# Attention inside a three-stage kernel: logits two tiles ahead, a third buffer of exponentials, and GpSimd's large sums tied to VectorE's maxima

## The diff under test

TensorE's logits run two tiles ahead of the transposes instead of one, and `Ex`, `nmax`, `esum` and `coef` have three buffers in place of two. ScalarE scales tile n+1 and copies `PT` of tile n ahead of the exponentials of tile n+2. The mix stands ahead of the step on TensorE and on VectorE. ScalarE's normalization of a later sequence is cut into halves, over tiles 4 to 7 of a sequence instead of 5 and 6. GpSimd's sums of 128x1024 wait until the first logits of a tile are ready, and VectorE's last statistics move from tile 0 to tile 7. The cuts leave out the renaming of buffers from `n % 2` to `n % 3`.

```diff
-        Ex = sb("Ex", [P, 2, 2, SEQ])
+        Ex = sb("Ex", [P, 3, 2, SEQ])
...
+        def pool_beside(pool, n):
+
+            if n < NT:
+                pool.wait_ge(s_ready[0], n + 1)
...
         def act_ex(act, n, m):
             act.wait_ge(max_done[m], n + 1)
-            if n >= 2:
-                act.wait_ge(pc_done, n - 1)
+            if n >= 3:
+                act.wait_ge(pc_done, n - 2)
                 if m == 1:
-                    act.wait_ge(pt_ready, n - 1)
+                    act.wait_ge(pt_ready, n - 2)
...
             pe_s(pe, 0)
+            pe_s(pe, 1)
             for n in range(NT):
                 b, t = n // TT, n % TT
-                if n + 1 < NT:
-                    pe_s(pe, n + 1)
+                if n + 2 < NT:
+                    pe_s(pe, n + 2)
...
                 pe_pt(pe, n)
                 if t % 2 == 0 and n >= 2:
                     pe_pv(pe, n // 2 - 1)
+                if t % 2 == 1 and n >= 3:
+                    pe_mix(pe, (n - 3) // 2)
                 if b + 1 < BATCH and t < STEPS:
                     pe.wait_ge(pt_done, n + 1)
                     pe_step(pe, b + 1, t)
-                if t % 2 == 1 and n >= 3:
-                    pe_mix(pe, (n - 3) // 2)
...
         def _(act):
...
                 if n + 1 < NT:
-                    act_ex(act, n + 1, 0)
-                    act_ex(act, n + 1, 1)
+                    act_scale(act, n + 1)
                 act_pt(act, n)
-                if n + 1 < NT:
-                    act_scale(act, n + 1)
+                if n + 2 < NT:
+                    act_ex(act, n + 2, 0)
+                    act_ex(act, n + 2, 1)
...
-                if b + 2 < BATCH and t == 5:
-                    act_y(act, b + 2)
-                if b + 2 < BATCH and t == 6:
-                    act_xn(act, b + 2)
+                if b + 2 < BATCH and t in (4, 5):
+                    act_y(act, b + 2, t - 4)
+                if b + 2 < BATCH and t in (6, 7):
+                    act_xn(act, b + 2, t - 6)
...
         def _(dve):
...
                 if n + 1 < NT:
-                    dve_max(dve, n + 1, 0)
-                    dve_max(dve, n + 1, 1)
                     dve_coef(dve, n + 1)
+                if n + 2 < NT:
+                    dve_max(dve, n + 2, 0)
+                    dve_max(dve, n + 2, 1)
+                if n + 1 < NT:
+                    dve_pc(dve, n + 1)
                 if t % 2 == 0 and n >= 2:
                     dve_ct(dve, n // 2 - 1)
-                if n + 1 < NT:
-                    dve_pc(dve, n + 1)
+                if t % 2 == 1 and n >= 3:
+                    dve_o(dve, (n - 3) // 2)
                 if b + 1 < BATCH and t < STEPS:
                     dve_step(dve, b + 1, t)
-                if t % 2 == 1 and n >= 3:
-                    dve_o(dve, (n - 3) // 2)
...
         def _(pool):
...
-            for b in range(BATCH):
-                if b + 2 < BATCH:
-                    pool_sum(pool, b + 2)
+            for n in range(NT):
+                b, t = n // TT, n % TT
+                if b + 2 < BATCH and t == 0:
+                    pool_beside(pool, n + 2)
+                    pool_sum(pool, b + 2)
+                if b + 2 < BATCH and t == 1:
+                    pool_beside(pool, n + 2)
+                    pool_add(pool, b + 2)
...
-                if b >= 1:
+                if b >= 1 and t == 5:
+                    pool_beside(pool, n + 2)
                     pool_x(pool, b - 1)
-                if b + 2 < BATCH:
+                if b + 2 < BATCH and t == 6:
+                    pool_beside(pool, n + 2)
                     pool_xr(pool, b + 2)
```

More of the change, by code:

```diff
@@ L964, in attention_phase @@
         acol = sb("acol", [NL, 1])
-        nmax, esum = sb("nmax", [P, 2, 2]), sb("esum", [P, 2, 2])
-        rec, coef = sb("rec", [P, 2]), sb("coef", [P, 2, 2])
+        nmax, esum = sb("nmax", [P, 3, 2]), sb("esum", [P, 3, 2])
+        rec, coef = sb("rec", [P, 2]), sb("coef", [P, 3, 2])
         ss = sb("ss", [P, 2, TT])
@@ L1020, in pool_sum, with pool_add @@
                                     ALU.add).then_inc(yy_done, 1)
+        def pool_add(pool, b):
             pool.wait_ge(yy_done, b + 1)
             nc.gpsimd.tensor_tensor(x_of(b), x_of(b), yy[:, b % 2, 0, :, :], ALU.add).then_inc(xc_done, 1)
+        def pool_beside(pool, n):
+            if n < NT:
+                pool.wait_ge(s_ready[0], n + 1)
         def dve_st(dve, b):
@@ L1036, in bst_count @@
             if last:
-                return min(BATCH, b + 4) + b + 1
-            return b + 1 if b < 4 else b + 1 + (b - 3)
+                return min(BATCH, b + 5) + b + 1
+            return b + 1 if b < 4 else b + 1 + (b - 4)
         def pool_roots(pool, b):
@@ L1059, in pool_roots, with act_y @@
             nc.gpsimd.tensor_scalar(nmr[:, q, :], tmp[:, :], -1.0, None, ALU.mult).then_inc(roots_done, 1)
-        def act_y(act, b):
-            act.wait_ge(roots_done, b + 1)
-            if b >= 1:
-                act.wait_ge(r1_ready, b)
-                act.wait_ge(xr_done, b)
-            for t in range(TT):
+        def act_y(act, b, h):
+            if h == 0:
+                act.wait_ge(roots_done, b + 1)
+                if b >= 1:
+                    act.wait_ge(r1_ready, b)
+                    act.wait_ge(xr_done, b)
+            for t in range(4 * h, 4 * h + 4):
                 i = nc.scalar.activation(Y[:, t, :], X[:, b * TT + t, :], ACT.Identity,
@@ L1069, in act_y, with act_xn @@
             i.then_inc(y_done, 1)
-        def act_xn(act, b):
-            act.wait_ge(y_done, b + 1)
-            if b >= 1:
+        def act_xn(act, b, h):
+            act.wait_ge(y_done, 2 * b + h + 1)
+            if h == 0 and b >= 1:
                 act.wait_ge(xT_ready, 2 * b)
-            for t in range(TT):
+            for t in range(4 * h, 4 * h + 4):
                 i = nc.scalar.activation(xn[:, t, :], Y[:, t, :], ACT.Copy, scale=rmsin[:, b % 2, t:t + 1])
-                if t % 4 == 3:
-                    i.then_inc(xn_done, 1)
+            i.then_inc(xn_done, 1)
         def pool_xr(pool, b):
-            pool.wait_ge(y_done, b + 1)
+            pool.wait_ge(y_done, 2 * b + 2)
             nc.gpsimd.tensor_tensor(x_of(b), x_of(b), Y[:, :, :], ALU.add).then_inc(xr_done, 1)
@@ L1253, in dve_max @@
             dve.wait_ge(s_ready[m], n + 1)
-            nc.vector.tensor_reduce(nmax[:, n % 2, m:m + 1], psE[:, m, :], AX.X, ALU.max, negate=True).then_inc(max_done[m], 1)
+            nc.vector.tensor_reduce(nmax[:, n % 3, m:m + 1], psE[:, m, :], AX.X, ALU.max, negate=True).then_inc(max_done[m], 1)
         def act_ex(act, n, m):
             act.wait_ge(max_done[m], n + 1)
-            if n >= 2:
-                act.wait_ge(pc_done, n - 1)
+            if n >= 3:
+                act.wait_ge(pc_done, n - 2)
                 if m == 1:
-                    act.wait_ge(pt_ready, n - 1)
-            nc.scalar.activation(Ex[:, n % 2, m, :], psE[:, m, :], ACT.Exp, bias=nmax[:, n % 2, m:m + 1],
-                                 accum_out=esum[:, n % 2, m:m + 1]).then_inc(ex_done[m], 1)
+                    act.wait_ge(pt_ready, n - 2)
+            nc.scalar.activation(Ex[:, n % 3, m, :], psE[:, m, :], ACT.Exp, bias=nmax[:, n % 3, m:m + 1],
+                                 accum_out=esum[:, n % 3, m:m + 1]).then_inc(ex_done[m], 1)
         def dve_coef(dve, n):
@@ L1267, in dve_coef @@
             dve.wait_ge(ex_done[1], n + 1)
-            nc.vector.reciprocal(rec[:, :], esum[:, n % 2, :]).then_inc(rec_done, 1)
+            nc.vector.reciprocal(rec[:, :], esum[:, n % 3, :]).then_inc(rec_done, 1)
             dve.wait_ge(rec_done, n + 1)
             dve.wait_ge(pl_done, n // TT + 1)
-            nc.vector.tensor_tensor(coef[:, n % 2, :], rec[:, :], pl[:, n // TT % 2, :], ALU.mult).then_inc(coef_done, 1)
+            nc.vector.tensor_tensor(coef[:, n % 3, :], rec[:, :], pl[:, n // TT % 2, :], ALU.mult).then_inc(coef_done, 1)
         def act_scale(act, n):
             act.wait_ge(coef_done, n + 1)
-            nc.scalar.activation(Ex[:, n % 2, 0, :], Ex[:, n % 2, 0, :], ACT.Copy,
-                                 scale=coef[:, n % 2, 0:1]).then_inc(sc_done, 1)
+            nc.scalar.activation(Ex[:, n % 3, 0, :], Ex[:, n % 3, 0, :], ACT.Copy,
+                                 scale=coef[:, n % 3, 0:1]).then_inc(sc_done, 1)
         def dve_pc(dve, n):
@@ L1280, in dve_pc @@
             dve.wait_ge(coef_done, n + 1)
-            nc.vector.scalar_tensor_tensor(out=Ex[:, n % 2, 1, :], in0=Ex[:, n % 2, 1, :], scalar=coef[:, n % 2, 1:2],
-                                           in1=Ex[:, n % 2, 0, :], op0=ALU.mult, op1=ALU.add).then_inc(pc_done, 1)
+            nc.vector.scalar_tensor_tensor(out=Ex[:, n % 3, 1, :], in0=Ex[:, n % 3, 1, :], scalar=coef[:, n % 3, 1:2],
+                                           in1=Ex[:, n % 3, 0, :], op0=ALU.mult, op1=ALU.add).then_inc(pc_done, 1)
         def pe_pt(pe, n):
@@ L1286, in pe_pt @@
```

(43 more changed lines are left out.)

## The computation

```python
x = x + 0.5 * ffn(layernorm(x))              # 8 experts, top 2
a = layernorm(x)
xn = rms(a, w_norm_in)
p_medium, p_full = softmax(silu(xn.mean(1) @ router_w1) @ router_w2 + b2)[1:3]   # per sequence
ssm_out = ema_scan(lambdas, xn)              # along the tokens
q1, q2, k1, k2, v = xn @ wq1, xn @ wq2, xn @ wk1, xn @ wk2, xn @ wv              # 32 wide
a1 = softmax(q1 @ k1.T / sqrt(32));  a2 = softmax(q2 @ k2.T / sqrt(32))          # 1024 x 1024
mixed = ssm_out + (p_medium + p_full) * ((a1 - slr_lam * a2) @ v @ wo)           # last token: + p_full * landmarks
out = a + rms(concat(mixed, xn) @ mix_w, w_norm_out)
out = out + 0.1 * bus(out.mean(1))           # three small products per sequence
x = x + out
x = x + 0.5 * ffn(layernorm(x))
```

## The kernel as it stood

| what | value |
|---|---|
| time, median of 3 runs | 1963.36 us (1959.12 to 1966.65) |
| the profiled execution: its time, its span | 1963.61 us, 1961.9 us |
| its mean granted TensorE clock | 0.813 of full speed |
| busy over the span: TensorE, VectorE, ScalarE, GpSimd | 1435.5, 1158.0, 980.8, 723.2 us |
| 640 to 1460 us, about the attention: TensorE, VectorE, ScalarE, GpSimd | 582.70, 455.54, 385.68, 126.44 us of 820.00 |
| granted clock in that stretch | 0.69 |

### One profiled run, no edit

The page is one execution under the profiler, slowest core; times in us unless marked ns, Lnnn a source line. Parts: engine busy times, 40 slices in busy tenths (PEclk is TensorE's granted clock), DMA queues, the critical chain, the costliest instruction groups (busy, mean ns, idle before and its releaser), DMA issues. The chain is left out here.

```text
span 1961.9 us, 22305 instructions
## 1 busy us (share of the span) xinstructions
PE 1435.5 (73%) x6294; PEld 1090.0 (56%) x6294; DVE 1158.0 (59%) x2924; ACT 980.8 (50%) x1971; POOL 723.2 (37%) x700
## 2 busy tenths in 40 slices
PE   2279998999525777776768687777416999899970
PEld 2257776777424555555546455554415777677750
DVE  7767885666324655565655555555545788566641
ACT  2246665777325454545463646445103666567650
POOL 2746776444441011111111110000175677634443
PEclk9999999999856767676766767677557999999995
DMA  9666667666130000000000000000016666676629
GB/s 309 252 227 197 218 214 239 227 225 226 41 102 22 0 22 0 22 1 22 1 1 1 1 1 0 1 1 1 6 46 223 191 215 218 234 239 223 227 80 257
DMA packets 109418, 232.04 MB, mean 118 GB/s; under 512 B 15792, under 2 KB 65776, under 8 KB 98288
## 3 DMA queue, kind: packets, MB, share of 16 engines
q1 hardware_dynamic: 90176, 192.85, 30.8%
q0 software_dynamic: 18176, 37.52, 5.4%
q10 hardware_dynamic: 944, 0.25, 0.1%
HBM read 171.51 MB, written 59.06 MB: 118 GB/s over the span
## 5 line engine op out<-in xcount | busy, mean ns | idle before, releaser
L563 POOL DMA_INDIRECT ytok<-ffn_ysb,ffn_rowid x312 | 312.7, 1002 | 325.4 <-ACT ffn_ysb L310 245.8
L508 DVE TENSOR_TENSOR ffn_hl<-ffn_h,ffn_hh 128x512 fp32r<-128x512 f32 x312 | 216.0, 692 | 166.1 <-ACT ffn_hh L296 163.3
L557 POOL DMA_INDIRECT xsort<-ffn_xnd,ffn_sidx x256 | 261.9, 1023 | 137.4 <-issue 77.1
L296 ACT ACTIVATE ffn_hh<-ffn_h 128x512 fp32r<-128x512 f32 x312 | 197.2, 632 | 226.2 <-DVE ffn_h L503 225.3
L503 DVE TENSOR_TENSOR ffn_h<-ffn_rg,ffn_psU 128x512 f32<-128x512 f32 x312 | 213.0, 683 | 75.9 <-PE ffn_psU L174 60.2
L289 ACT ACTIVATE ffn_rg<-ffn_psG 128x512 f32<-128x512 f32 x312 | 184.4, 591 | 78.1 <-PE ffn_psG L174 77.4
L1262 ACT ACTIVATE at_Ex<-at_psE,at_nmax 128x1024 f32<-128x1024 f32 x128 | 142.2, 1111 | 155.6 <-DVE at_nmax L1254 155.6
L1353 POOL TENSOR_TENSOR at_rr<-at_ms,a_half 128x8 f32<-128x8 f32 x8 | 13.3, 1661 | 415.4 <-DVE at_ms L1349 415.4
L1254 DVE TENSOR_REDUCE at_nmax<-at_psE 128x1 f32<-128x1024 f32 x128 | 150.2, 1214 | 24.2 <-PE at_psE L1248 24.2
L172 PE MATMUL ffn_psG<-ffn_xsh,ffn_W 128*128 128x512 f32 x312 | 140.5, 450 | 0.0
L244 PE MATMUL ffn_psY<-ffn_hh,ffn_W 128*128 128x512 f32 x312 | 129.8, 416 | 13.6 <-ACT ffn_yTs L302 13.3
(11 more groups left out here) (251 smaller groups left out, 2943.3 us busy)
## 6 DMA issues: line engine op xcount, KB each, us to landing
ffn_W<-wsplit SPq DMA_DIRECT2D x78, 1024.0 KB, 5.2
ffn_W<-wsplit SPq DMA_DIRECT2D x78, 512.0 KB, 3.8
ffn_xs<-xsort SPq DMA_DIRECT2D x78, 260.0 KB, 3.8
wsplit<-ffn_W SPq DMA_DIRECT2D x8, 1536.0 KB, 7.5
at_yy<-ytok SPq DMA_DIRECT2D x16, 512.0 KB, 5.4
ffn_ysb<-ytok SPq DMA_DIRECT2D x16, 512.0 KB, 6.6
ffn_ysb<-in_weights SPq DMA_DIRECT2D x8, 768.0 KB, 9.0
ytok<-ffn_ysb,ffn_rowid POOLq DMA_INDIRECT x312, 3.3
```

The source lines that it names most:

```text
L296: nc.scalar.activation(hh[:, i % 2, f, :], h[:, n % 2, :], ACT.Copy).then_inc(hh_done, 1)
L508: nc.vector.tensor_tensor(hl[:, i % 2, f, :], h[:, n % 2, :], hh[:, i % 2, f, :].bitcast(F32), ALU.subtract).then_inc(hl_done, 1)
L557: pool.indirect_dma_start(xsort, bass.IndirectOffsetOnAxis(ap=sidx[:, t, r:r + 1], axis=0), xnd[:, ring(t), r, :], None).then_inc(scattere ...
L563: pool.indirect_dma_start(ytok, bass.IndirectOffsetOnAxis(ap=rowid[:, i, c:c + 1], axis=0), ysb[:, i % YR, c, :], None).then_inc(sent[i % ...
```

## A guess before measuring

The prediction took a loop through three engines, 12.5 us per tile, to bound the kernel; 9.6 us per tile, 2.9 less over 56 tiles, takes 162 us off, making 1800 us, with 1745 to 1865 holding it 8 times in 10.

## Measured

The kernel now needs 10.6% less time.

The kernel after takes 1755.0 us (median of 4 runs, 1754.07 to 1757.11) against 1963.33 us before in the same comparison: a ratio of 0.8941, 95% interval 0.8922 to 0.8961, or 208.3 us less.

A forecast was written before the change was run, and what follows sets the result against it.

The forecast's parts named there:

- a loop through three engines: Attention: logits, maxima, exponentials, PT copy, step, mix, next logits bound a tile at 12.5 us; no engine is full.
- three things: Attention loop: transposes' input ready a tile earlier, PT copied before exponentials, mix filling TensorE's wait; no separate sizes.
- closing the gaps would raise the granted clock: TensorE in attention: if its gaps close, clock rises from 0.69 and 9.5 us per tile shrinks towards 7.2.
- 9.6 us per tile: Attention tiles after the change: largest busy time plus what engines owe each other, 2.9 us less than before.
- some owing: Per attention tile: what the engines still owe each other, added to the largest busy time; no size given.
- tiles with the first two steps stay longer: Attention tiles with the first two steps: longer than others because VectorE and ScalarE chain there; no size given.
- No gain in the last sequence, which has no steps: Last sequence's attention tiles: gain of zero, so only 56 tiles counted.
- a few us per sequence at most: Attention: GpSimd's sums no longer meet VectorE's small operations, one of which took 2.27 us instead of some 0.2.
- 162 us: Whole attention loop: total predicted saving, 2.9 us per tile over 56 tiles.
- case of a clock that stays at 0.69: TensorE in attention: a tile can't go much below 10.5 us, end near 1850 us; no separate chance given.
- The one on the other side: Attention: step's PSUM tiles delay transposes, ScalarE's order delays exponentials; 0.3 us more per tile, 1980 us; slower by over 0.5%: 0.04.

## Looking back

### Why the prediction was right, and where it fell short

The main cause of the gain of 208.3 us is that the engines' orders no longer put maxima, exponentials, copy of PT, step and mix into one loop. The lead of the logits by two tiles opens about half of it: taken out of the kernel after it costs 108.7 us, and put alone into the kernel before it gives 99.3 us. The rest of the change without the lead is 100.2 us faster than the kernel before. The largest part of that rest is the mix ahead of the step, 41.6 us when it alone is taken out of the kernel after; smaller ones are ScalarE's normalization in halves, 19.0 us, and GpSimd's sums tied to the logits, 22.6 us. Some 16 us are put down to no single part.

- **What bounds the kernel.** The prediction read that no engine was full and that a loop through three engines set 12.5 us per tile. This held. In the loop over the tiles the exponentials waited for the maxima for 152.7 us before and for 0.0 after, and TensorE's idle time fell from 192.4 to 74.0 us.
- **What opens the loop.** It named three things: transposes whose input is ready a tile earlier, the copy ahead of the exponentials, and the mix that fills TensorE's wait. It gave them no prices of their own. With the order of the logits, copy and exponentials alone the kernel took 1864.65 us, and TensorE still waited 68.0 us for PT. With the mix put back behind the step the new kernel took 1796.59 us, 41.6 more. So the mix was a piece of its own.
- **The clock.** That closing the gaps would raise the granted clock was right: 0.69 became 0.83. In the loop of every other run TensorE's idle time was smaller and its clock higher than before, though the runs close to each other are not strictly in the order of their gaps: 192.4 us and 0.69 before, 133.5 and 0.75 with the lead alone, 140.3 and 0.77 with the lead undone, 98.3 and 0.80 with the mix behind the step, 76.8 and 0.82 with the halves undone, 85.7 and 0.83 with the sums untied, 74.7 and 0.83 with two buffers, 74.0 and 0.83 after. TensorE's busy time for nearly the same work fell by 92.8 us of the 211.2 that the loop lost. No run held the clock still, so this is a split of the trace and no cause shown by itself.
- **The size per tile.** The prediction took 9.6 us per tile from busy times and some owing; this was mis-sized. From the first tile of the first sequence to that of the last, ScalarE's scaling of the exponentials started 699.7 us apart before and 509.5 after, so 56 tiles gave 190.2 us and not 162. That is 9.1 us per tile. It had TensorE's 9.5 us of busy time shrink towards 7.2 and added what the engines still owe each other, without a price for each; in the new kernel TensorE was busy for 7.8 us and idle for 1.3 us per tile. It also held that tiles with the first two steps stay longer, as VectorE and ScalarE chain there. They do wait so: over the loop of the new kernel VectorE waited 20.8 us for ScalarE's copies in the first steps (`xnTh`), and ScalarE 46.0 us for VectorE's copies in the second (`arow`), ahead of which VectorE itself waited 26.9 us for TensorE's products. But a longer tile came for the second step alone: 14.8 us from scaling to scaling (17.3 before), against 9.7 with the first step and 9.8 with the third. The forecast of 1800 us was 45 us too high, though within its range.
- **The last sequence.** "No gain in the last sequence, which has no steps" was the step that failed outright. From its first scaling to its last it took 61.5 us before and 40.5 after, 21.0 us less. The loop of logits, maxima, exponentials and copy is there too, and the lead opens it without any step: the kernel with the lead alone needed 45.7 us, the new kernel with the lead undone 59.5.
- **GpSimd.** The prediction said that GpSimd's sums would no longer meet VectorE's small operations and that this was "a few us per sequence at most"; its 162 us had no term for it. The size was right: without the ties of the sums to the logits the new kernel took 1777.56 us, 22.6 us more, or 2.8 us for each of eight sequences. That the meetings end was wrong: VectorE's 64 coefficients took 22.9 us before and 17.4 after, the longest 2.21 us, where 64 at the median of 0.161 us would take 10.3.
- **ScalarE's halves and the third buffer.** The prediction had no term for the halved normalization, which is worth 19.0 us: with it whole at two tiles the new kernel took 1773.97 us. It put nothing on the third buffer, and with two buffers the time stays at 1755.61 us.
- **The rivals.** Its case of a clock that stays at 0.69, near 1850 us, did not come. The one on the other side, in which the step's PSUM tiles hold up the transposes and ScalarE's order delays the exponentials, so that the loop only turns elsewhere, did not either. The transposes' waits for the step's results grew only from 21.9 to 27.1 us, and ScalarE's new wait for the coefficients, 90.6 us, is smaller than the 152.7 us for the maxima that it replaces.

### What to carry to other kernels

Where each engine runs in program order and none is full, look for the loop in their orders: list who waits for whom in one tile, and start work earlier whose inputs are already there, or move it into the wait that ends last; that was worth 108.7 us for the logits and 41.6 us for the mix. A long wait is not yet a price: in the new kernel with the lead of the logits undone ScalarE waited 146.3 us for the maxima (152.7 in the kernel before), and 100.2 us of the gain stayed. Tiles that seem outside the change can hold the same loop, so sum over all of them. A further buffer brings nothing where an engine's order already forces the old one to be read out, as 1755.61 us with two buffers and 1755.0 with three show.

### What the runs showed of the hardware

Beside GpSimd's sums of 128x1024 the smallest operation of VectorE was held up (1.21 us instead of 0.16) and a large one was not (two maxima in 2.35 us). In the kernel after, beside a sum:

```profile
877.82 2.35 DVE L1261 TENSOR_REDUCE at_nmax<-at_psE 128x1 f32<-128x1024 f32 x2
...
877.87 2.36 POOL L1403 TENSOR_TENSOR at_O<-X,at_O 128x1024 f32<-128x1024 f32 x1 [10.52 <-PE at_psE L1255]
...
897.57 2.36 POOL L1019 TENSOR_TENSOR at_yy<-at_yy 128x1024 f32<-128x1024 f32 x1 [9.62 <-PE at_psE L1255]
...
898.73 1.21 DVE L1278 TENSOR_TENSOR at_coef<-at_rec,at_pl 128x2 f32<-128x2 f32 x1
```

Two maxima over PSUM take 2.35 us beside a sum, as the pair at 869.88 us does with none beside it. The coefficients, two elements per partition from two inputs in SBUF, take 1.21 us instead of 0.16 and end at 899.94 us, when the sum ends (899.93). Over the whole kernel after, the 128 maxima took 1.206 to 1.225 us each, the 64 coefficients 0.160 to 2.210 us. Size alone does not decide: in the kernel before, VectorE's weighted sum of 128x1024 from two inputs in SBUF took 2.29 us at 1100.15 us, where its median is 1.28, beside a sum of GpSimd that ended at 1101.36 us. Both operations that were held up read two inputs in SBUF, the maxima one in PSUM; no run changed that alone, so the cause is not shown. The tie to the first logits of a tile does not exclude the meeting: here VectorE was still at earlier statistics, those that moved to tile 7, when the logits were ready.
